# Maxima over the partitions by TensorE and a row maximum instead of GpSimd, and two score tiles per instruction

### Which function is being tuned?

```python
xn = layernorm(x)
q, k = l2norm(queries(xn @ Wqg)), l2norm(keys(xn @ Wkv))          # 16 heads, 16 wide
v, g = l2norm(values(xn @ Wkv)), gates(xn @ Wqg)                  # 64 wide
attn = square(relu(einsum('bhid,bhjd->bhij', q, k)))
out = tanh_norm(einsum('bhij,bhjd->bhid', attn, v)) * tanh(silu(g))
attention = out @ Wout
# routing: sigmoid(x @ router.T), best 2 of 4 groups, best 4 of the 8 experts
h = silu(einsum('th,eih->tei', xn, gate_w)) * einsum('th,eih->tei', xn, up_w)
routed = einsum('te,teh->th', combine, einsum('tei,ehi->teh', h, down_w))
return x + attention + routed + shared
```

### What does the change do?

The GpSimd reduction over the partitions goes. In its place TensorE multiplies the column `top` with the identity, which lays it out as a row in PSUM (`turn_tops`); VectorE takes the row's maximum (`row_maxima`); and a second small matmul spreads it over the partitions (`spread_tops`). Both matmuls stand at fixed places between others on TensorE. The gates' bound and the second group's are now handled together, in rounds 5 and 6, and not in rounds 3 to 7; GpSimd's folds, and the maxima that feed them, come earlier. The two score tiles of a step now lie in one PSUM tensor of two banks, and one relu and one square each treat both.

```diff
-LATE_AT = 6
-FOLDS_BEFORE, FOLDS_FIRST, FOLDS_EACH = 1, 4, 2
-GATE_MAX_AT, WO_MAX_AT = (2, 3), (4, 5)
+LATE_AT = 4
+TURN_AT, SPREAD_AT = LATE_AT + 1, LATE_AT + 2
+FOLDS_BEFORE, FOLDS_FIRST, FOLDS_EACH = 1, 4, 3
+GATE_MAX_AT, WO_MAX_AT = (1, 2), (3, 4)
 FIRST_LOADS = 4
 CHUNKS_AFTER = 3, 6
...
-WARM_TURNS = 16
+WARM_TURNS = 6, 4, 6
 SCORES_AFTER = 2
+EARLY_TOPS_AFTER = 3, 4
...
-        sections = [slice(0, V_AT), slice(V_AT, G_AT), slice(G_AT, WA_W)]
-        QK, VAL, GATE = range(3)
-        GU, DO = (3, 5), (4, 6)
+        QK, VAL, GATE = 0, 1, 4
+        GU, DO = (2, 5), (3, 6)
+        SPLIT_BEFORE = 2
+        sections = {QK: slice(0, V_AT), VAL: slice(V_AT, G_AT), GATE: slice(G_AT, WA_W)}
+        SCALED_WITH = (GU[0], GATE)
...
-        sim = [ps(f"sim{n}") for n in range(4)]
+        sim_pair = [ctx.enter_context(nc.psum_tensor(f"sim_pair{n}", [P, 2, T], F32)) for n in range(2)]
+        sim = [sim_pair[n // 2][:, n % 2, :] for n in range(4)]
...
+        TOPS_AT = 2 * P
...
-            def square(b, n):
-                dve.wait_ge(relu_done, upto(b, TILES, n + 1))
-                tile = ring[:, n % NR_, :]
-                tt(tile, tile, tile, ALU.mult).then_inc(square_done, 1)
+            def square(b, s):
+                dve.wait_ge(relu_done, upto(b, TILES, 2 * s + 2))
+                tiles = ring[:, 2 * s % NR_:2 * s % NR_ + 2, :]
+                tt(tiles, tiles, tiles, ALU.mult).then_inc(square_done, 2)
...
+            def row_maxima(n, turn, bank):
+                dve.wait_ge(top_turned, turn)
+                v.tensor_reduce(row_top[0:n, 0:1], bank[0:n, TOPS_AT:TOPS_AT + P], AX.X, ALU.max).then_inc(
+                    row_top_done, 1)
+            def scales(g, n, turn, bank):
                 link = Chain(scale_step[g], 0, SCALE_STEPS)
                 dve.wait_ge(every_done, turn)
                 c = slice(g, g + n)
                 for k in range(g, g + n):
-                    ins = v.tensor_scalar(power[:, k:k + 1], every[:, k:k + 1], floor[k], None, ALU.max)
+                    at = TOPS_AT + P + k - g
+                    ins = v.tensor_scalar(power[:, k:k + 1], bank[:, at:at + 1], floor[k], None, ALU.max)
...
-                if b == 0 and i == LATE_AT + 1:
-                    yield scales(GU[1], 2, 5)
+                if b == 0 and i == SPREAD_AT + 1:
                     yield constants(1)
-                if b == 0 and i == GATE_AT[0] - 1:
-                    yield scales(GATE, 1, 4)
...
-            norm, scales_qk, maxima, routing = layernorm(0), scales(QK, 1, 1), largest_early(), route(0)
+            norm, scales_qk, maxima, routing = layernorm(0), scales(QK, 1, 1, acc[1]), largest_early(), route(0)
             some(norm, NB + 5)
             braid(largest_wa(QK, 1), some_of(norm, 3))
+            some(norm, 2)
+            row_maxima(1, 1, acc[1])
             some(norm, 2)
             braid(scales_qk, norm)
             low_wa(QK)
             first_tokens_lo()
+            rest(largest_wa(VAL, KD))
+            row_maxima(1, 2, acc[1])
             some(maxima, 1)
-            rest(largest_wa(VAL, KD))
-            rest(scales(VAL, 1, 2))
+            rest(scales(VAL, 1, 2, acc[1]))
             some(maxima, 1)
             low_wa(VAL)
             rest(eps_of(QK, eps_qk, 0))
@@ -949,8 +963,10 @@
             some(maxima, 2)
             rest(maxima)
             dve.wait_ge(small_loaded, SMALL)
-            some(routing, 5)
-            braid(scales(GU[0], 2, 3), some_of(routing, 4))
+            some(routing, 2)
+            row_maxima(2, 3, side)
+            some(routing, 3)
+            braid(scales(GU[0], 2, 3, side), some_of(routing, 4))
...
+                    if b == 0 and i == TURN_AT:
+                        and_light(row_maxima(3, 4, side2))
+                    if b == 0 and i == SPREAD_AT:
+                        and_light(rest(scales(GATE, 3, 4, side)))
...
-            def relu(b, n):
-                act.wait_ge(sim_full, upto(b, TILES, n + 1))
-                if n >= NR_:
-                    act.wait_ge(av_step, upto(b, STEPS, (n - NR_) // 2 + 1))
+            def relu(b, s):
+                act.wait_ge(sim_full, upto(b, TILES, 2 * s + 2))
+                if 2 * s >= NR_:
+                    act.wait_ge(av_step, upto(b, STEPS, s - NR_ // 2 + 1))
                 elif b == 0:
-                    if n < 2 * NB - 2:
-                        act.wait_ge(sums_done, n + 1)
+                    if s < NB - 1:
+                        act.wait_ge(sums_done, 2 * s + 2)
                 else:
-                    act.wait_ge(a_done, upto(later(b, -1), NP_, n + 1))
-                a(ring[:, n % NR_, :], sim[n % 4][:, :], ACT.Relu).then_inc(relu_done, 1)
+                    act.wait_ge(a_done, upto(later(b, -1), NP_, 2 * s + 2))
+                a(ring[:, 2 * s % NR_:2 * s % NR_ + 2, :], sim_pair[s % 2][:, :, :], ACT.Relu).then_inc(relu_done, 2)
...
-            def largest_everywhere(g, n, turn):
-                pool.wait_ge(top_done, turn)
-                pool.partition_all_reduce(every[:, g:g + n], top[:, g:g + n], P,
-                                          bass.bass_isa.ReduceOp.max).then_inc(every_done, 1)
...
-                        if n == GATE_MAX_AT[-1] + 1:
-                            largest_everywhere(GATE, 1, 4)
-                        if n == LATE_AT:
-                            largest_everywhere(GU[1], 2, 5)
...
-            largest_everywhere(QK, 1, 1)
             folding = fold_late()
-            largest_everywhere(VAL, 1, 2)
             for n in range(NQ):
                 lower_qk(n)
-            some_folds(FOLDS_BEFORE)
-            largest_everywhere(GU[0], 2, 3)
-            some_folds(FOLDS_FIRST)
+            some_folds(FOLDS_BEFORE + FOLDS_FIRST)
...
+            def turn_tops(g, n, count, bank):
+                pe.wait_ge(top_done, count)
+                mm(bank[0:n, TOPS_AT:TOPS_AT + P], top[:, g:g + n], id32[:, :], start=True,
+                   stop=True).then_inc(top_turned, 1)
+            def spread_tops(n, turn_of, bank):
+                at = TOPS_AT + P
+                pe.wait_ge(row_top_done, turn_of)
+                mm(bank[:, at:at + n], row_top[0:n, 0:1].to_broadcast([n, P]), id32[0:n, 0:n], start=True,
+                   stop=True).then_inc(every_done, 1)
+            def warm_up(n):
+                for _ in range(n):
+                    turn(acc[0][:, 0:P], id32[:, :], id32[:, :])
             pe.wait_ge(id_loaded, 16)
-            for _ in range(WARM_TURNS):
-                turn(acc[0][:, 0:P], id32[:, :], id32[:, :])
+            warm_up(WARM_TURNS[0])
+            turn_tops(QK, 1, 1, acc[1])
+            warm_up(WARM_TURNS[1])
+            spread_tops(1, 1, acc[1])
+            warm_up(WARM_TURNS[2])
             turn_tokens(0, 0)
             turn_tokens(0, 1)
             pe.wait_ge(wa_lo, 1)
             for n in range(NQ):
                 queries_keys(0, n, first_banks[n])
+                if n == 0:
+                    pe.wait_ge(scale_step[QK], 1)
+                    turn_tops(VAL, 1, 2, acc[1])
+                if n == 1:
+                    spread_tops(1, 2, acc[1])
...
+                if m == EARLY_TOPS_AFTER[0]:
+                    pe.wait_ge(score_done, 1)
+                    turn_tops(GU[0], 2, 3, side)
+                if m == EARLY_TOPS_AFTER[1]:
+                    spread_tops(2, 3, side)
...
+                        if b == 0 and i == TURN_AT:
+                            turn_tops(GATE, 3, 5, side2)
...
+                        if b == 0 and i == SPREAD_AT:
+                            spread_tops(3, 4, side)
```

More of the change, by code:

```diff
@@ L182, in build_layer @@
         up_scale, attn_scale, out_scale = sb("up_scale", [P, 2]), sb("attn_scale", [P, 2]), sb("out_scale", [P, 2])
-        sections = [slice(0, V_AT), slice(V_AT, G_AT), slice(G_AT, WA_W)]
-        QK, VAL, GATE = range(3)
-        GU, DO = (3, 5), (4, 6)
+        QK, VAL, GATE = 0, 1, 4
[3 more added lines that the diff above has]
+        SCALED_WITH = (GU[0], GATE)
         GU_W = 2 * KD * P
-        floor = [2.0 ** -40, 2.0 ** -40, 2.0 ** -40, 2.0 ** -6, 2.0 ** -20, 2.0 ** -6, 2.0 ** -20]
+        floor = [2.0 ** -40, 2.0 ** -40, 2.0 ** -6, 2.0 ** -20, 2.0 ** -40, 2.0 ** -6, 2.0 ** -20]
         wa_squares = [sb(f"wa_squares{g}", [P, KD]) for g in range(2)]
@@ L193, in build_layer @@
         gate_top, wo_top, warm = sb("gate_top", [P, KD]), sb("wo_top", [P, 2]), sb("warm", [P, 1])
-        top, every = sb("top", [P, 7]), sb("every", [P, 7])
+        top, row_top = sb("top", [P, 7]), sb("row_top", [4, 1])
         power, scale = sb("power", [P, 7]), sb("scale", [P, 7])
@@ L253, in build_layer @@
         side, side2, unit_bank = sim[3], sim[2], sim[0]
+        TOPS_AT = 2 * P
         first_banks = [wk, sim[0], sim[1], av, acc[0], acc[1]]
-        wa_loaded = [sem(f"wa_loaded{n}") for n in range(3)]
+        wa_loaded = {g: sem(f"wa_loaded{g}") for g in (QK, VAL, GATE)}
```

(46 more changed lines are left out.)

### Where does the old version spend its time?

One profiled execution on the slowest core, in us unless ns is written; L12 is line 12 of the kernel. 1 busy time (PEld: TensorE's weight loads), 2 busy tenths in 40 slices (PEclk: granted clock), 3 DMA queues, 4 the chain that ended last, 5 costly groups with the idle time before them and its releaser, 6 DMA issues.

```text
span 424.5 us, 6084 instructions; the slowest of 8 cores (417.8 to 424.5 us)
## 1 busy us (share of the span) xinstructions
PE 351.4 (83%) x1984; PEld 183.3 (43%) x1984; DVE 308.8 (73%) x638; ACT 228.3 (54%) x407; POOL 119.1 (28%) x98
## 2 busy tenths in 40 slices
PE   1797175869709779899899993999999999999994
PEld 1373031324305344544355572544454445455483
DVE  3690799999935689989966795356675887664874
ACT  3674551445633557675874761266456455654851
POOL 0005077444424034112111153221213521212173
PEclk9799568899978989999999996899999999999999
DMA  7934997201100103121002695200102110102131
GB/s 205 321 127 131 122 262 255 105 26 32 37 26 1 38 14 100 49 74 26 26 5 73 111 119 162 86 2 25 51 25 86 40 51 31 44 2 77 27 100 50
DMA packets 19967, 33.39 MB, mean 79 GB/s; under 512 B 2720, under 2 KB 12064, under 8 KB 19040
## 3 DMA queue, kind: packets, MB, share of 16 engines
q1 hardware_dynamic: 19936, 33.01, 29.7%
HBM read 29.72 MB, written 3.28 MB: 78 GB/s over the span
## 4 chain that ended last, share of the span: by engine, by line
issue 58%; POOL 18%; DVE 9%; DMA 8%; SPq 4%; PE 2%; POOLq 1%; ACT 0%; DVEq 0%
POOL hl L1387 8%; DMA slots<-w_exp 4%; DMA kt<-qk_rows 3%; POOL v_sb L1380 3%; DVE ring L687 3%; POOL qk_st L1403 3%; SPq L413 1%; POOL sq_u L1403 1%; POOL sq_a L1403 1%; POOL agg L1366 1%; DVE x_sb L554 1%; DVE hf L706 1%; SPq L422 1%; PE wk L1435 1%; DVE vn_a L597 1%
## 5 line engine op out<-in xcount | busy, mean ns | idle before, releaser
L687 DVE TENSOR_TENSOR ring<-ring 128x512 f32<-128x512 f32 x128 | 94.4, 775 | 35.9 <-ACT ring L1193 35.8
L1387 POOL TENSOR_TENSOR hl<-hf,hh 128x512 f16<-128x512 f32 x36 | 43.4, 1205 | 207.2 <-ACT hh L1209 192.0
L1435 PE MATMUL wk<-xh,slots 128*128 128x512 f16 x260 | 70.5, 396 | 12.7 <-DVE slots L806 11.7
L1193 ACT ACTIVATE ring<-sim 128x512 f32<-128x512 f32 x128 | 70.8, 596 | 15.7 <-PE sim L1522 12.1
L1541 PE MATMUL av<-ring,v_sb 128*64 128x512 f32 x256 | 65.2, 620 | 13.0 <-DVE ring L687 12.9
L1209 ACT ACTIVATE hh<-hf 128x512 f16<-128x512 f32 x36 | 22.6, 627 | 76.1 <-DVE hf L706 76.1
L1565 PE MATMUL acc<-slots,hh 128*128 128x256 f16 x144 | 40.4, 281 | 16.7 <-POOL hl L1387 15.8
L1435 PEld LDWEIGHTS wk<-xh,slots 128*128 128x128 f16 x260 | 23.0, 100 | 47.4 <-issue 25.8
L1567 PE MATMUL acc<-slots,hl 128*128 128x256 f16 x144 | 40.6, 282 | 0.0
L1566 PE MATMUL acc<-slots,hh 128*128 128x256 f16 x144 | 40.5, 282 | 0.0
L1435 PE MATMUL wk<-xl,slots 128*128 128x512 f16 x130 | 40.1, 391 | 0.0
(11 more groups left out here) (265 smaller groups left out, 666.4 us busy)
## 6 DMA issues: line engine op xcount, KB each, us to landing
comb<-comb_rows SPq DMA_DIRECT2D x32, 256.0 KB, 3.3
slots<-w_exp SPq DMA_DIRECT2D x6, 1152.0 KB, 16.1
comb<-head_rows SPq DMA_DIRECT2D x32, 128.0 KB, 3.0
raw_wa<-wa SPq DMA_DIRECT2D x2, 1024.0 KB, 15.8
qt<-qk_rows SPq DMA_DIRECT2D x16, 128.0 KB, 5.1
kt<-qk_rows SPq DMA_DIRECT2D x16, 128.0 KB, 9.0
qk_rows<-qk_st SPq DMA_DIRECT2D x6, 256.0 KB, 2.2
x_sb<-x SPq DMA_DIRECT2D x2, 512.0 KB, 10.1
```

Of the source, the lines that this page charges most:

```text
L687: tt(tile, tile, tile, ALU.mult).then_inc(square_done, 1)
L1193: a(ring[:, n % NR_, :], sim[n % 4][:, :], ACT.Relu).then_inc(relu_done, 1)
L1387: tt(hl[:, n % 2, :], hf[:, n % 2, :], hh[:, n % 2, :], ALU.subtract).then_inc(h_lo, 1)
L1435: ins = mm(dst, w[k], xx[k], start=first and i == 0, stop=last and i == n - 1)
```

### What were the times without the change?

| what | before |
|---|---|
| time, median of 2 runs | 425.04 us (424.85 to 425.23) |
| profiled execution | 426.24 us, span of the slowest core 424.5 us |
| span of the 8 cores | 417.8 to 424.5 us |
| granted TensorE clock of the 8 cores | 0.932 to 0.959 |
| busy TensorE / VectorE / ScalarE / GpSimd | 351.4 / 308.8 / 228.3 / 119.1 us |
| relu of a score tile, ScalarE | 128 of 596 ns, 70.8 us |
| square of a score tile, VectorE | 128 of 775 ns, 94.4 us |

### What happened to the run time?

The edit saved 4.7% of the run time.

| what | before | after |
|---|---|---|
| time, median | 424.76 us (10 runs) | 405.44 us (12 runs) |
| ratio, with its 95% interval | 1 | 0.9533 (0.9501 to 0.9565) |
| span of the 8 cores, profiled executions | 417.8 to 424.5 us | 398.2 to 400.9 us |
| granted clock of the 8 cores | 0.932 to 0.959 | 0.961 to 0.974 |

The ratio leaves out a few executions in which one die ran at a lower clock, and the medians take in all. The kernel became 19.3 us faster.

The account below looks back on a forecast made before the run. The prediction took GpSimd's idle gaps around its reductions to hold back the start-up and rounds 5 and 7, with TensorE nearly full from round 8. Sum: 425 - 8 - 9 - 4 - 2 + 3 = 405 us, between 398 and 413.

Parts of the forecast that it names:

- The gaps belong to the change of kind of instruction: Around GpSimd reductions: some 6 us standstill ahead, 7.5 to 13 us behind, whenever GpSimd goes between kinds of instruction.
- The waits for the late reductions, 9 us in round 5 and 4 us in round 7: TensorE waits 9.98 us in round 5, 3.22 and a little over 2 us in round 7; gains 9 and 4 us.
- Start-up, 8 us: Low halves of queries and keys and the first expert's scale ready 7 to 9 us earlier; gain 8 us.
- The pairs, about 2 us, in the first rounds: Paired relu and square save VectorE perhaps 0.1 us per pair; only rounds 1 to 5 gain, about 2 us.
- Cost of denser folds and small matmuls, 3 us: Three folds a round instead of two beside a full VectorE, and small matmuls at fixed places, cost about 3 us.
- The way to no gain that was named: VectorE-bound rounds 1 to 5 slow by over 1 us each; pairs add 0.5 us in 64 steps (32 us): 430 us.

### Why was the prediction right?

The forecast was 405 us and the time is 405.44 us. The mechanism was right, but three of the five terms were off by 2 to 3 us, and the number is this close because their errors cancelled. The main cause of the measured gain is the idle time of GpSimd around each partition reduction, not the 0.37 us that it is recorded with. With the changed kernel's five matmul reductions kept and one unread GpSimd reduction added in round 4, the kernel took 413.99 us and not 405.44 us. With the three start-up reductions added in the same way it took 410.29 us. The changed kernel without the pairs took 406.22 us, so the matmul reductions, with the schedule around them, are 18.8 of the 19.3 us. The two additions make 13.4 us. The second late reduction was not put back; its share of some 6 us is read from the leads. A lead is how much earlier a milestone comes than in the kernel before, by the median of the 8 cores of one execution, and is good to about 1 us.

- **The gaps belong to the change of kind of instruction: right.** With the unread reduction GpSimd stood still for 5.71 us ahead of it and 7.14 us behind it, on the way from a tensor operation and back to one. Between two reductions there is no such gap. In the kernel before the second start-up reduction follows the first with no tensor operation between, and begins 0.25 us after the start of the instruction that makes its bound (rows below). With the start-up reductions unread it began 4.21 us behind the end of the first on one core, and the shortest gap from a reduction to a tensor operation in any of the runs is 6.6 us. Nor does the reduction go on working behind its recorded end: the third one of the kernel before ends at 45.38 us on core 4, and VectorE read its result at 45.42 us. The Trainium skill, GPSIMD Engine Reference, section 2.1 Instruction dispatch, says that the first call to a freshly loaded GpSimd kernel pays about 6 us for loading its code, with no instruction in the profile to show for it. The gaps of 5.5 to 7.8 us from a tensor operation to a reduction agree in size, though here they come each time; those behind a reduction, 6.6 to 13.1 us, are longer, and no run here shows that it is code loading in either.
- **The waits for the late reductions, 9 us in round 5 and 4 us in round 7: right in sum, each off by 2.** The leads grew by 7.0 and 6.2 us there, 13.2 in place of 13 us. Round 5 was priced by TensorE's idle 9.98 us on the slowest core; the median of the cores is 8.8 us. The wait cost at least 1.2 us more than itself, as TensorE's clock had fallen (last section), which the prediction left out, and some 3 us came back as other waits: one is TensorE's wait for the row of bounds that its own small matmul needs (1.8 us on core 7), and the rest was not followed. Round 7 was priced from TensorE's waits on one core, 3.22 us and a little over 2 us more. The median of the first is 2.5 us, and on seven of the eight cores the clock fell behind it too (by 0.3 to 1.2 us for the next twelve matmuls). No run takes the rest of the 6.2 us apart.
- **Start-up, 8 us: mis-sized.** At the first scores the lead is 5.3 us, and putting the three reductions back unread took 5.2 us of it away and 4.9 us of the time. (In between more is seen: at the low hidden half of round 1 the lead is 11.9 us, 8.9 us of which the unread reductions take away, but 3.8 us of it are lost again by round 4.) The 8 us were read on the page's core, whose first scores came at 58.73 us; the median of the cores is 55.7 us. And I priced the wait of 11.70 us before the first expert product, which counts for little: with the reductions unread the product came at 44.18 us and the scores still at 55.57 us. The scores wait for queries and keys that go out to memory and come back, so the low halves on GpSimd, at 18.93 us and not near 30 us, are what moved the start.
- **The pairs, about 2 us, in the first rounds: about right.** In the kernel before with the pairs and nothing else they were worth 2.7 us by round 4 and 1.3 to 3.6 us in the end. Between round 7 and the second sequence this lead grew by 1.4 us more, which the changed kernel's doesn't, so how much of it the first rounds hold is not settled. The estimate of 0.1 us a pair for VectorE was low (0.275 us by busy time). Beside the matmul reductions their worth is not resolved (405.44 against 406.22 us).
- **Cost of denser folds and small matmuls, 3 us: about right, but argued.** From round 1 to 4 3.8 us of the lead were lost (4.6 us without the pairs), but a part of that is the early lead of the start-up running out: with the start-up reductions back, unread, the same rounds lost 2.1 us. VectorE is full there in both kernels and has more to do in these rounds in the new one, as one fold more on GpSimd runs beside it and the maxima of the gates and the output weights come a round earlier. No run took these apart.

That the sum came out within 1 us is luck. Up to round 4 the terms made 7 us (8 for the start-up, 2 for the pairs, less 3) and the lead was 8.1 us; the late reductions made 13 and were 13.2 us; and 1.2 us (21.9 less 20.7 us) went again in the second sequence, as they do with the pairs alone. The way to no gain that was named, 0.5 us of latency in all 64 steps, did not come: the second sequence lost 1.2 us in 32 steps.

The timeline of the kernel before on core 4: VectorE's bound and the second reduction, and VectorE's first use of the third one's result:

```profile
19.50 0.15 DVE L779 TENSOR_SCALAR top<-wa_squares 128x1 int32<-128x1 int32 x1
...
19.75 0.35 POOL L1346 PARTITION_ALL_REDUCE every<-top  x1 [7.46 <-DVE top L779]
...
45.42 0.21 DVE L790 TENSOR_SCALAR power<-every 128x1 f32<-128x1 f32 x2 [12.94 <-POOL every L1346]
```

### What carries over to other kernels?

Where an engine's idle time ends in "issue" on both sides of one rare kind of instruction, price the instruction with these gaps and not with its recorded duration. Here a reduction recorded with 0.37 us came with 13 us of standstill. In a round, where other engines needed GpSimd soon, one cost 6 to 8.5 us of the kernel's time; the three of the start-up cost 4.9 us together. Two such instructions in a row cost one change and not two. A cheap test of the price is to add one more that nobody reads. Read the start of an execution on all cores, as the slowest core's page can hold a delay that is its own: the low halves of the queries and keys began at 32.84 us there and between 29.36 and 30.81 us on the other seven.

### What did the runs show of the hardware that was not expected?

**A GpSimd instruction stretches VectorE's smallest operations to its own end.** The same routing operations of the start-up, on 64 elements and fewer. First VectorE in the kernel before on core 4, where GpSimd stood still until 32.84 us:

```profile
31.38 0.23 DVE L628 TENSOR_TENSOR sc_b<-sc_s,bias_sb 128x64 f32<-128x64 f32 x1 [0.28 <-issue]
...
31.64 0.19 DVE L632 TENSOR_TENSOR pmax<-sc_b 128x32 f32<-128x32 f32 x1
...
31.87 0.19 DVE L633 TENSOR_TENSOR pmin<-sc_b 128x32 f32<-128x32 f32 x1
```

VectorE and then GpSimd in the kernel after, on core 7:

```profile
30.55 0.54 DVE L635 TENSOR_TENSOR sc_b<-sc_s,bias_sb 128x64 f32<-128x64 f32 x1
31.13 1.82 DVE L639 TENSOR_TENSOR pmax<-sc_b 128x32 f32<-128x32 f32 x1
...
33.21 1.36 DVE L640 TENSOR_TENSOR pmin<-sc_b 128x32 f32<-128x32 f32 x1
```

```profile
28.12 2.89 POOL L1372 TENSOR_TENSOR agg<-slots 128x768 f32<-128x768 f32 x2
31.09 1.81 POOL L1376 TENSOR_TENSOR agg<-agg 128x768 f32<-128x768 f32 x1
33.05 1.48 POOL L1372 TENSOR_TENSOR agg<-slots 128x768 f32<-128x768 f32 x1
```

An operation of 0.19 us became one of 1.36 or 1.82 us, and it ended when GpSimd's did: at 32.95 us (31.13 + 1.82) where GpSimd's add ended at 32.90 us (31.09 + 1.81). The Trainium skill, GPSIMD Engine Reference, section 8 Key points, says that GpSimd shares its SBUF interfaces with VectorE, with contention for VectorE's instructions with two SBUF inputs; the stretched ones here have two. The reductions' gaps kept GpSimd out of the way on core 4 alone. On the other seven cores of the kernel before GpSimd was back by then, and all but one of these operations were stretched there too. On core 7:

```profile
32.17 1.04 DVE L632 TENSOR_TENSOR pmax<-sc_b 128x32 f32<-128x32 f32 x1
```

```profile
32.02 1.14 POOL L1352 TENSOR_TENSOR hh<-ring,hh 128x512 f16<-128x512 f32 x1
```

**A wait of TensorE costs more than itself, as the clock falls.** Twelve matmuls stand behind the wait for the low hidden half in round 5. The rows are the first of them and the first of the group that follows them, on core 7, in the kernel before, the kernel after, and the changed kernel with the unread reduction in round 4.

```profile
124.15 0.37 PE L1565 MATMUL acc<-slots,hh 128*128 128x256 f16 x1 [9.28 <-POOL hl L1387]
...
126.66 1.39 PE L1435 MATMUL wk<-xh,slots 128*128 128x512 f16 x4
```

```profile
108.74 0.27 PE L1567 MATMUL acc<-slots,hh 128*128 128x256 f16 x1
...
110.05 1.03 PE L1437 MATMUL wk<-xh,slots 128*128 128x512 f16 x4
```

```profile
114.59 0.37 PE L1575 MATMUL acc<-slots,hh 128*128 128x256 f16 x1 [5.89 <-POOL hl L1403]
...
117.10 1.23 PE L1445 MATMUL wk<-xh,slots 128*128 128x512 f16 x4
```

The twelve took 2.51 us behind a wait of 9.28 or of 5.89 us, and 1.31 us without one. All 8 cores show the same (2.51 or 2.52 us behind waits of 5.89 to 9.98 us, 1.31 us without). In the kernel before the granted clock of core 7 was 0.50 from 120 to 125 us, where this wait ended, which is the level of 1.2 GHz. So the late GpSimd cost TensorE 1.2 us in these twelve on top of the wait itself.

The gap behind a reduction was longer in the start-up (8.5 to 13.1 us with the unread ones) than in the rounds (6.9 to 8.4 us with the unread one). What makes it so was not tried.
